# Layer 1 of a graph network: adjacency product first, with the node features as TensorE's stationary operand

**Trace summary.** One profiled execution on the slowest core, in us unless ns is written; L12 is line 12 of the kernel. 1 busy time (PEld: TensorE's weight loads), 2 busy tenths in 40 slices (PEclk: granted clock), 3 DMA queues, 4 the chain that ended last, 5 costly groups with the idle time before them and its releaser, 6 DMA issues.

```text
span 327.2 us, 4790 instructions; the slowest of 8 cores (315.2 to 327.2 us)
## 1 busy us (share of the span) xinstructions
PE 302.4 (92%) x1668; PEld 260.2 (80%) x1668; DVE 229.0 (70%) x641; ACT 126.4 (39%) x264; POOL 81.4 (25%) x89
## 2 busy tenths in 40 slices
PE   7859589999998999998999999999999999999990
PEld 6746487888787788886887888889898999999990
DVE  3667358586856856678879533477977888789885
ACT  4511112523342445543553223554433434445533
POOL 3012001012103300792446001642310404031111
PEclk9796959999999999999999999999999999999998
DMA  7987898013030030040330400000000000000113
GB/s 193 213 287 188 168 265 260 27 39 98 24 107 2 2 126 2 0 128 2 125 123 13 128 0 0 2 0 2 1 1 2 0 2 0 3 0 2 64 65 128
DMA packets 14135, 22.85 MB, mean 70 GB/s; under 512 B 2592, under 2 KB 3360, under 8 KB 14112
## 3 DMA queue, kind: packets, MB, share of 16 engines
q1 hardware_dynamic: 14112, 22.55, 24.2%
HBM read 20.45 MB, written 2.10 MB: 69 GB/s over the span
## 4 chain that ended last, share of the span: by engine, by line
PE 71%; DVE 11%; SPq 7%; DMA 5%; issue 3%; ACT 3%; DVEq 0%
PE bank L416 42%; PE bank L423 9%; PE bank L601 7%; DMA bias_v<-in_L_gnn_Wv_b_dram 5%; PE bank L406 5%; SPq L273 4%; PE bank L576 3%; DVE blocks L1012 3%; PE bank L624 2%; DVE bias_hop L1105 1%; ACT xs L779 1%; SPq L302 1%; ACT nodes L765 1%; DVE featT L1004 1%; DVE bank L1077 1%
## 5 line engine op out<-in xcount | busy, mean ns | idle before, releaser
L1004 DVE TENSOR_TENSOR nodes<-bank,nodes 128x512 fp32r<-128x512 f32 x48 | 33.2, 691 | 44.7 <-ACT nodes L765 44.5
L765 ACT ACTIVATE nodes<-bank 128x512 fp32r<-128x512 f32 x48 | 28.7, 598 | 85.2 <-PE bank L416 74.8
L416 PE MATMUL bank<-w_hop_edge_gcn,featT 128*128 128x256 f32 (+3 forms) x300 | 54.4, 336 | 2.2 <-DVE w_hop_edge_gcn L1004 2.2
L416 PE MATMUL bank<-w_hop_q_v_qk,featT 128*128 128x320 f32 (+1 forms) x288 | 55.8, 343 | 0.0
L416 PEld LDWEIGHTS bank<-w_hop_edge_gcn,featT 128*128 128x128 f32 x300 | 47.8, 207 | 8.4 <-ACT w_hop_edge_gcn L765 2.3
L416 PEld LDWEIGHTS bank<-w_hop_q_v_qk,featT 128*128 128x128 f32 x288 | 46.6, 189 | 4.4
L416 PE MATMUL bank<-w_gcn_v,featT 128*128 128x512 f32 x192 | 47.7, 397 | 0.0
L360 POOL TENSOR_TENSOR cols<-cols 128x1 f32<-128x1 f32 x32 | 18.1, 565 | 110.5 <-DVE cols L1024 110.5
L416 PEld LDWEIGHTS bank<-w_gcn_v,featT 128*128 128x128 f32 x192 | 35.6, 188 | 8.1
L779 ACT ACTIVATE xs<-xs,cols 128x512 f32<-128x512 f32 (+1 forms) x32 | 25.3, 804 | 19.2 <-DVE cols L1029 19.2
L416 PE MATMUL bank<-w_hop_k,featT 128*128 128x512 f32 x96 | 27.5, 435 | 4.3 <-ACT w_hop_k L765 4.2
(11 more groups left out here) (132 smaller groups left out, 463.8 us busy)
## 6 DMA issues: line engine op xcount, KB each, us to landing
raw<-in_L_gnn_Wk_dram SPq DMA_DIRECT2D x12, 256.0 KB, 7.0
raw<-in_L_gnn_W_dram SPq DMA_DIRECT2D x12, 256.0 KB, 9.2
xT_raw<-in_xT_dram SPq DMA_DIRECT2D x8, 256.0 KB, 4.7
xs<-in_x_dram SPq DMA_DIRECT2D x8, 256.0 KB, 4.9
out_dram<-xs SPq DMA_DIRECT2D x7, 256.0 KB, 2.0
raw<-in_L_gnn_Wv_dram SPq DMA_DIRECT2D x4, 256.0 KB, 12.4
raw<-in_L_gnn_Wq_w_dram SPq DMA_DIRECT2D x4, 256.0 KB, 3.6
raw<-in_L_gnn_Wk_w_dram SPq DMA_DIRECT2D x4, 256.0 KB, 3.9
```

Source lines behind the costliest of these rows:

```text
L416: last = mm(dst, featT[:, p % IN_FLIGHT, a, c, :], w[:, b, c, cols], start=c == 0 and i == 0, stop=stop and c == C - 1 and i == 2)
L765: return nc.scalar.activation(dst, src, ACT.Copy)
L1004: ve.tensor_tensor(dst, src, high.bitcast(F32), ALU.subtract).then_inc(done, 1)
```

**Old kernel.**

| | before |
|---|---|
| time, median of 3 runs | 327.95 us (327.86 to 329.02) |
| span of the profiled execution, slowest core / all cores | 327.2 us / 315.2 to 327.2 us |
| busy: PE, DVE, ACT, POOL | 302.4, 229.0, 126.4, 81.4 us |
| window 117 to 222 us (layer 1's slots): PE, DVE, ACT, POOL busy | 103.64, 70.86, 45.48, 41.38 us |
| granted TensorE clock in that window | 1.00 |
| one 128x512 operation: DVE tensor-tensor, ACT activation, POOL tensor-tensor | 0.69, 0.60, 1.30 us |

**Reference program.**

```python
def gcn_layer(x, adj, W, b):                      # layer 1 has three of these
    support = einsum('bnf,fh->bnh', x, W)         # 64 nodes, 512 features
    return einsum('bnm,bmh->bnh', adj, support) + b
x = layernorm(x + L0(x, adj))                     # three hops with an edge softmax
h = relu(gcn_layer(x, adj, W1, b1))
h = relu(gcn_layer(h, adj, W2, b2))
x = layernorm(x + gcn_layer(h, adj, W3, b3))      # layer 1, the one that changes
x = layernorm(x + L2(x, adj))                     # attention with adj
x = layernorm(x + L3(x, adj))                     # gate
```

**Modification.** The layer computes (A·x)·W in place of A·(x·W). `aggregate` now comes first in a slot and has the node features as stationary operand and the turned adjacency as moving one, so A·x comes out turned, in four chunks of features: for each chunk one matmul of 256 columns (high of x with both parts of A) and one of 128 columns (low of x with the high part of A). The two column groups are put together by ScalarE (`agg_part`, copies one) and VectorE (`agg_sum`), then split by ScalarE (`feat_high`) and GpSimd (`feat_low`). `product` then has the 12 matmuls of 512 columns, and its result has nodes on the partitions: VectorE adds the bias in PSUM (`hidden`), ScalarE and VectorE apply relu and split (`x_high`, `x_low`). All 24 groups of four transpositions are gone. TensorE's loop is `product(k)`, `aggregate(k + 3)`. The residual's bias on GpSimd moves from step 0 to step 1 of a pair. A fourth `nodes` buffer is added.

```diff
-        nodes = [sb(f"nodes{i}", [P, 2, D], F32R) for i in range(3)]
+        nodes = [sb(f"nodes{i}", [P, 2, D], F32R) for i in range(4)]
-        support_ps, feat_ps, setup_ps = [bank[1], bank[7]], [bank[6], bank[0], bank[2], bank[4]], [bank[3], bank[5]]
+        agg_ps = [b[:].rearrange("p (c a n) -> p c a n", c=C, a=2) for b in (bank01, bank67)]
+        product_ps, setup_ps = [bank[2], bank[4]], [bank[3], bank[5]]
...
+            def feat_low(k):
+                pool.wait_ge(s["feat_hi"], k + 1)
+                q = slot_pair(k) % IN_FLIGHT
+                nc.gpsimd.tensor_tensor(featT[:, q, L], chunks(row_scratch[:, k % 2, :]), featT[:, q, H].bitcast(F32),
+                                        ALU.subtract).then_inc(s["feat_lo"], 1)
+                if slot_step(k) == 1:
+                    q = slot_pair(k)
+                    residual_bias(q, s["node_lo"], first_slot(q) + 1, bias_gcn3, s["x1_bias"])
...
-                if p + 3 == PAIRS:
-                    turn1(0)
-                if p + 3 == PAIRS:
-                    turn1(1)
...
+            def aggregate(k):
+                pe.wait_ge(s["node_hi"], k + 1)
+                pe.wait_ge(s["node_lo"], k + 1)
+                if k == 0:
+                    pe.wait_ge(s["y2_lo"], PAIRS)
+                    pe.wait_ge(s["edge_i"], PAIRS)
+                elif k == 1:
+                    pe.wait_ge(s["edge_sum"], PAIRS)
+                    pe.wait_ge(s["trans0T_lo"], PAIRS)
+                else:
+                    pe.wait_ge(s["agg_sum"], k - 1)
+                pe.wait_ge(s["adjT_lo"], 1)
+                x, aT = slot_nodes(k), adjT[:, slot_pair(k)]
+                for c in range(C):
+                    dst, cols = agg_ps[k % 2][:, c], slice(c * P, (c + 1) * P)
+                    mm(dst, x[:, H, cols], aT, start=True, stop=False)
+                    last = mm(dst[:, 0, :], x[:, L, cols], aT[:, H, :], start=False, stop=True)
+                last.then_inc(s["agg_mm"], 1)
+            def product(k):
-                if k < 2:
-                    pe.wait_ge(s[("edge_i", "trans0T_lo")[k]], PAIRS)
+                if k == 0:
+                    pe.wait_ge(s["y1_lo"], PAIRS - 1)
+                elif k == 1:
+                    pe.wait_ge(s_sum[0], PAIRS - 1)
+                elif slot_step(k - 2) < GCN_STEPS - 1:
+                    pe.wait_ge(s["node_lo"], k - 2 + IN_FLIGHT + 1)
+                else:
+                    pe.wait_ge(s_sum[1], slot_pair(k - 2) + 1)
-                rows_times(support_ps[k % 2], slot_pair(k), (w_gcn1, w_gcn2, w_gcn3)[slot_step(k)]) \
-                    .then_inc(s["support_mm"], 1)
-            def aggregate(k):
-                pe.wait_ge(s["node_hi"], k + 1)
-                pe.wait_ge(s["node_lo"], k + 1)
-                q = slot_pair(k)
-                pe.wait_ge(s["adjT_lo"], 1)
-                mix(feat_ps[q % IN_FLIGHT], adjT[:, q], nodes[k % 3]).then_inc(s["gcn_mm"], 1)
-            def turn_hidden(k):
-                pe.wait_ge(s["hidden"], hidden_count(k))
-                turn(feat_ps[slot_pair(k) % IN_FLIGHT], row_scratch[:, k % 2, :]).then_inc(s["turn_hidden_mm"], 1)
+                rows_times(product_ps[k % 2], slot_pair(k), (w_gcn1, w_gcn2, w_gcn3)[slot_step(k)]) \
+                    .then_inc(s["product_mm"], 1)
...
             mix_hop1(PAIRS - 2)
-            support(0)
+            aggregate(0)
             mix_hop0(PAIRS - 2)
             mix_hop1(PAIRS - 1)
-            turn1(2)
-            support(1)
+            aggregate(1)
+            product(0)
             mix_hop0(PAIRS - 1)
-            turn1(3)
-            aggregate(0)
+            aggregate(2)
+            product(1)
+            aggregate(3)
+            aggregate(4)
             for k in range(2, SLOTS):
-                support(k)
-                if slot_step(k - 2) < GCN_STEPS - 1:
-                    turn_hidden(k - 2)
-                elif turned_after(k) is not None:
-                    turn1(turned_after(k))
-                if k == SLOTS - 2:
-                    turn2(0)
-                    turn2(1)
-                aggregate(k - 1)
+                product(k)
+                if k + AHEAD < SLOTS:
+                    aggregate(k + AHEAD)
                 for group in setup_after.get(k, ()):
                     setup(group)
+                if k in (SLOTS - 3, SLOTS - 2):
+                    turn2(k - SLOTS + 3)
             query(0, 0)
-            aggregate(SLOTS - 1)
...
-                else:
-                    x1T_high(0)
-                if p + 3 == PAIRS:
-                    x1T_high(1)
...
-            def node_high(k):
-                high(nodes[k % 3][:, H], support_ps[k % 2], s["support_mm"], k + 1, s["node_hi"])
-            def hidden_high(k):
-                q = slot_pair(k)
-                act.wait_ge(s["turn_hidden_mm"], hidden_count(k))
-                nc.scalar.activation(feat(q, H), chunks(feat_ps[q % IN_FLIGHT]), ACT.Relu).then_inc(s["feat_hi"], 1)
+            def x_high(k):
+                dst, q = slot_nodes(k)[:, H], slot_pair(k)
+                if slot_step(k) > 0:
+                    act.wait_ge(s["hidden"], hidden_count(k - IN_FLIGHT))
+                    nc.scalar.activation(dst, product_ps[k % 2], ACT.Relu).then_inc(s["node_hi"], 1)
+                    return
+                if k >= IN_FLIGHT:
+                    act.wait_ge(s["agg_mm"], k - IN_FLIGHT + 1)
+                elif k > 0:
+                    act.wait_ge(*((s["hop1_mm"], PAIRS - 1), (s["hop1_mm"], PAIRS), (s["hop_mm"], PAIRS))[k - 1])
+                high(dst, xs[:, q, :], s_norm[0], q + 1, s["node_hi"])
+            def agg_part(k):
+                wait(act, s["feat_lo"], k - 1)
+                act.wait_ge(s["agg_mm"], k + 1)
+                copy(chunks(row_scratch[:, k % 2, :]), agg_ps[k % 2][:, :, 1, :]).then_inc(s["agg_part"], 1)
+            def feat_high(k):
+                high(feat(slot_pair(k), H), chunks(row_scratch[:, k % 2, :]), s["agg_sum"], k + 1, s["feat_hi"])
...
-            for k in range(2, SLOTS):
-                node_high(k)
-                if slot_step(k - 2) < GCN_STEPS - 1:
-                    hidden_high(k - 2)
-                elif turned_after(k) is not None:
-                    x1T_high(turned_after(k))
-                if k == SLOTS - 2:
-                    x2T_high(0)
-                    x2T_high(1)
-                if k in (4, 5):
-                    normalise(0, PAIRS - 6 + k)
+            for k in range(1, SLOTS):
+                if k == 1:
+                    x_high(3)
+                    agg_part(2)
+                if k == 2:
+                    agg_part(3)
+                if k + AHEAD < SLOTS:
+                    x_high(k + AHEAD)
+                if 2 <= k < SLOTS - 2:
+                    agg_part(k + 2)
+                if k == 1:
+                    feat_high(2)
+                if k == 2:
+                    feat_high(3)
+                if 2 <= k < SLOTS - 2:
+                    feat_high(k + 2)
+                if k >= SLOTS - 2:
...
-            def node_low(k):
-                low(nodes[k % 3][:, L], support_ps[k % 2], nodes[k % 3][:, H], s["node_hi"], k + 1, s["node_lo"])
+            def x_low(k):
+                q, x = slot_pair(k), slot_nodes(k)
+                if slot_step(k) == 0:
+                    low(x[:, L], xs[:, q, :], x[:, H], s["node_hi"], k + 1, s["node_lo"])
+                    return
+                dve.wait_ge(s["node_hi"], k + 1)
+                ve.scalar_tensor_tensor(out=x[:, L], in0=product_ps[k % 2], scalar=0.0, in1=x[:, H].bitcast(F32),
+                                        op0=ALU.max, op1=ALU.subtract).then_inc(s["node_lo"], 1)
-                dve.wait_ge(s["gcn_mm"], k + 1)
-                ve.tensor_tensor(row_scratch[:, k % 2, :], feat_ps[slot_pair(k) % IN_FLIGHT], bias_gcn[slot_step(k)][:],
-                                 ALU.add).then_inc(s["hidden"], 1)
-            def hidden_low(k):
-                q = slot_pair(k)
-                dve.wait_ge(s["feat_hi"], k + IN_FLIGHT + 1)
-                ve.scalar_tensor_tensor(out=feat(q, L), in0=chunks(feat_ps[q % IN_FLIGHT]), scalar=0.0,
-                                        in1=feat(q, H).bitcast(F32), op0=ALU.max, op1=ALU.subtract) \
-                    .then_inc(s["feat_lo"], 1)
+                dve.wait_ge(s["product_mm"], k + 1)
+                ve.tensor_tensor(product_ps[k % 2], product_ps[k % 2], bias_gcn[slot_step(k)][:], ALU.add) \
+            def agg_sum(k):
+                part = chunks(row_scratch[:, k % 2, :])
+                dve.wait_ge(s["agg_part"], k + 1)
+                ve.tensor_tensor(part, agg_ps[k % 2][:, :, 0, :], part, ALU.add).then_inc(s["agg_sum"], 1)
...
-            for k in range(2, SLOTS):
-                node_low(k)
-                if slot_step(k - 2) < GCN_STEPS - 1:
-                    hidden_low(k - 2)
-                elif turned_after(k) is not None:
-                    x1T_low(turned_after(k))
```

(191 more changed lines are left out.)

7 lines of the change are left out of this document (removed).

**Predicted.** TensorE was taken to bound layer 1. Saving 5 us, less 1.7 at slot 6, 1.5 at the start and 1 to 2 elsewhere, was given as -0.5 to -2; taking -2 gave 326.0 us, range 321.5 to 330.5.

**Effect.** New time over old: 1.058, so slower.

The median time went from 327.95 us (5 runs, 327.3 to 329.0) to 345.94 us (5 runs, 345.3 to 349.0): a ratio of 1.058, 95% interval 1.053 to 1.063. The prediction was 326.0 us. Runs in which the cores of one die showed a lower clock than the others, one of these five among them, are left out of the ratios and of the experiments' times.

A forecast was written before the change was run, and what follows sets the result against it.

The forecast's parts named there:

- The saving on TensorE: Layer 1: a slot loses transpositions and gets cheaper mixing, 1.14 - 0.94 = 0.2 us less, about 5 us over 24 slots.
- The one-slot path: Layer 1, product(k-1) to aggregate(k+3): 3.3 to 3.5 us against 3.7; VectorE's other work beyond about 0.6 us idles TensorE.
- slot 6: Layer 1, tensor-scalar of the row weights beside four GpSimd operations: some 3 us of TensorE idle time, 1.7 more than before.
- the key bias: The two key-bias slots of layer 1: 1 to 2 us of TensorE idle time expected there.
- the start: Start of layer 1: product(0) waits for a chain of four engines, 1 to 2 us more, summed as +1.5.
- Its own terms: Whole kernel: -5 saved, +1.7 at slot 6, +1.5 at the start, +1 to 2 elsewhere, given as about -0.5 to -2 us.
- GpSimd's hold on VectorE: Slots 2 to 19: GpSimd, nearly always busy, holds up VectorE's tensor-scalar and small operations; 0.3 us a slot, 4 at slot 6.
- The clock: Layer 1: TensorE's granted clock was read as 1.00 before the change; no term was given for a lower one.
- The strongest way to the other side: Slots 2 to 19: GpSimd repeatedly holds up VectorE with TensorE waiting behind, 331 us; chance of a slower kernel 0.21.

**Why the prediction was wrong.**

The change cost 18 us (327.95 to 345.94) because it took slack out of a loop that TensorE had kept full, and the other engines' lists were not laid out for that. Before, the result of a mixing was wanted two slots later. Now the result of `product(k - 1)` has to go through bias, relu and split before `aggregate(k + 3)`, which stands right behind `product(k)`: one slot. Two things filled the missing slack: less urgent instructions ahead of urgent ones in the lists of VectorE and ScalarE, and GpSimd's new operation, beside which VectorE's operations ran longer. On one core TensorE idled 15.1 us in the 136.6 us from the end of layer 0 to layer 2's scores, and on one core before it idled none in the 118.2 us of that stretch. The sum from one to the other: 118.2, less 3.1 of TensorE's work at full clock (118.2 to 115.06, the busy time of a run in which it hardly waited), plus 15.1 of waits, plus 6.5 by which its busy time grew (115.06 to 121.54), in matmuls at half clock and in the ends of matmuls that a wait lays bare: 136.7.

**The saving on TensorE: right in mechanism, too large.** It was priced at 0.2 us a slot, 5 us in all, from the chain's rows (0.44 us of transpositions and 0.70 of mixing against four chunks of 0.18 + 0.06). The chunks did cost 0.93 us. But two of the 24 groups of transpositions lay outside the stretch that TensorE bounds, and the twelve matmuls of a product took 2.84 to 2.85 us where they had taken 2.79 to 2.81; 3.1 us were left. Why a product took longer is open.

**The one-slot path: seen, and its bill left incomplete. This is the step that failed.** The prediction had the path from one product to the mixing behind the next at 3.3 to 3.5 us against 3.7 and said that VectorE's other work beyond 0.6 us in a slot would become idle time of TensorE. It then charged slot 6, the key bias and the start, 4.2 to 5.2 us in all, and gave nothing to layer 2's setup; the waits alone came to 15.1 us. At the setup VectorE's list had copies of TensorE's setup products ahead of the bias addition, so the urgent addition waited for TensorE work that came later in time: waits of 2.56, 1.71 and 1.71 us, with the clock at half behind two of them on the slowest core. With those copies and ScalarE's part one slot later, all else as in the change, the kernel took 335.3 us, 10.6 less. These instructions had stood at the end of the same turns before, and TensorE did not wait then: the path had two slots.

**The order on the path.** VectorE made the sum for the mixed features, idling 1.15 us for ScalarE's copy, ahead of the low part that was wanted first. The prediction counted copy and sum in the path as if it had to be so. With sum and low part exchanged the stretch fell by 6.2 us (131.2 in place of 137.4), and with the setup's copies one slot later as well the kernel took 332.5 to 334.8 us.

**The sum.** Its own terms, -5, +1.7, +1.5 and +1 to 2, give -0.8 to +0.2 us, that is 327.2 to 328.2 us, and not the -0.5 to -2 that it was given as; the forecast of 326.0 took -2. This slip is small beside the 18 us that were lost.

**GpSimd's hold on VectorE: named as the way to lose, and given too little.** It was tied to one tensor-scalar of slot 6, which had taken 4.89 us; that one took 1.05 us now, and the forecast of 3 us there was wrong. The 4.89 us had been read on the slowest core. Before the change the same instruction beside the same four GpSimd operations took 4.88 and 4.89 us on two cores and 1.11 to 1.12 on the other six, and after it 1.05 to 1.07 on all eight, though GpSimd ran back to back there too. What decides between the two is open. The hold was spread instead over small operations: the one-column shift of the normalisation took 1.24 us in place of 0.15 beside product(10), (11) and (12), and 3.46 us once at the join with layer 2; ScalarE's normalisation stood behind it, and behind that the copy, the sum and the low part that TensorE waited for. With GpSimd's new operation cut to one column the kernel took 338.3 us, 7.6 less, and on top of both orders it took the last 6 us of the stretch (123.5 to 117.5), some 0.9 us of them at product(0), which had waited for the operation itself. The Trainium skill, "SBUF — State Buffer", section "SBUF: two separate sides", says that a VectorE operation with two inputs in SBUF and a GpSimd operation that reads SBUF shut each other out for a whole instruction. By that rule the operations that read one input from PSUM are safe, and the trace agrees: the bias addition, the sum and the low part from PSUM took 0.69, 0.69 and 0.68 us on average, while the low part with both inputs in SBUF (x_low of a first step) took 0.94, and one key-bias operation 1.66 where the others took 0.68 to 0.69. The shift of 3.46 us was out for longer than one instruction: GpSimd ran three beside it, of 1.28 us and twice 1.26.

Such holds were not new. Before the change two key-bias operations took 1.26 and 1.64 us and one shift 1.13 us, and TensorE did not wait for them. With one slot of slack it did: in the kernel with both orders changed 1.65 us was the wait behind the product at the key bias, and it was gone with GpSimd's operation short.

**The clock: not in the sum.** The granted clock was 1.00 in the slots before, and the prediction kept it there. On the slowest core it was 0.50 (1.2 GHz) for some microseconds after waits of 0.95 and 2.56 us: products of 4.58 and 5.08 us by the records in place of 3.0. In the run with both orders changed, two cores with the same instructions took 122.0 us at a clock of 1.00 and 125.1 at 0.97. So a wait could have a second bill behind it; on the core of the sum above all of them came to at most 6.5 us. No run changed the clock by itself.

**The start: near in its waits, without the clock.** 1 to 2 us were forecast; the waits were 0.84, 0.61 and 0.95 us, 2.4 together, and on four of the eight cores the half clock added 1.6 (a product of 4.58 us in place of 3.03).

The strongest way to the other side, GpSimd holding up VectorE again and again, was given as 331 us. It had one of the two causes, and missed the setup's copies and the clock. What the runs settle: with both orders changed and GpSimd's operation short, which leaves the low part of the mixed features out, the kernel took 326.7 us, 1.0008 (0.997 to 1.004) of the kernel before. So the two orders and GpSimd's operation, with the clock that follows them, account for all of the loss. Even then little of the gain on TensorE is left: a core at full clock took 116.7 us for the stretch in place of 118.2, the waits at the start being most of the difference to 115.1, and four cores lost 1.6 to 2.2 us more at a clock of 0.97 to 0.99. What no run here shows is a kernel with the low part kept and made at no cost to VectorE.

**What to carry to other kernels.**

When a change turns round which product comes first, write down for every operand how many slots lie between its making and its use, before and after; then walk the in-order list of each engine on the path and ask of every instruction ahead of the urgent one what it waits for, also of those that the change does not touch. Here copies that had been free with two slots of slack cost 10.6 us at one. A saving of 3 us on a full engine is soon lost if the engine stops: some of the stops had TensorE at half clock behind them. And before a price is taken from one row of the slowest core, look at the same row on the other cores: 4.89 us here was 1.12 us on six of eight.

**What was not expected of the hardware.**

A VectorE operation of one column (0.15 us) took 1.24 us, and once 3.46 us, while GpSimd ran operations of 1.3 to 1.7 us back to back; so the length of an operation says little about what a hold costs. GpSimd's operations were stretched too: low parts of weights and features took 1.73 to 1.75 us in place of 1.30 where they ran beside VectorE's operations on two SBUF inputs:

```profile
165.46 0.96 DVE L1041 TENSOR_TENSOR nodes<-xs,nodes 128x512 fp32r<-128x512 f32 x1
...
165.83 1.73 POOL L363 TENSOR_TENSOR w_hop_k<-raw,w_hop_k 128x512 fp32r<-128x512 f32 x1
...
166.35 1.24 DVE L1066 SCALAR_TENSOR_TENSOR cols<-cols 128x1 f32<-128x1 f32 x1
```

The half clock did not go by the length of the wait. At the start of layer 1 every core of one run waited 2.4 to 2.6 us in two or three pieces, and four of them had the half clock behind it and four had not:

```profile
115.98 3.04 PE L441 MATMUL bank<-w_gcn_m,featT 128*128 128x512 f32 x12 [0.92 <-issue]
```

This is product(0) on core 1; on core 3, with a wait of 0.95 us, it took 4.58 us. Further on it was the other way round: after a wait of 1.6 us the next product took 4.66 us on core 1 and 3.35 on core 3. On core 3 the clock fell after the second of two waits of 1.71 us, and not after the first.
